# Per-sample dot-product matmuls in four column groups, resident gather indices, and staged slots placed by ScalarE

## The chip, the cores and the metric

The kernel runs on one core of a Trainium2 chip. The metric is the device time of one execution in microseconds (us). The engines are PE (TensorE), DVE (VectorE), ACT (ScalarE), POOL (GpSimd) and SP (SyncE, which here only issues transfers). Each engine runs its own instructions in order and waits on semaphores.

## The reference: what is computed

This is the top of a recommendation model for 2048 samples. Each sample has a dense vector of 128 numbers and 26 embedding rows of 128 numbers, one from each of 26 tables, chosen by its 26 indices. The 27 vectors are multiplied with each other, and the 351 products of different vectors go into a small network together with the dense vector:

```
combined = concatenate([dense[:, None, :], embeddings], axis=1)        # 2048 x 27 x 128
inter    = einsum('bfd,bgd->bfg', combined, combined)                   # 2048 x 27 x 27
z        = concatenate([dense, inter[:, iu, ju]], axis=1)               # iu < ju: 351 pairs
h        = concatenate([z, dense], axis=1)
h        = maximum(h @ W_top1 + b_top1, 0)                              # 607 -> 512
h        = maximum(h @ W_top2 + b_top2, 0)                              # 512 -> 256
y        = h @ W_top3                                                   # 256 -> 1
```

Everything is float32.

## The kernel before

**Tiles.** The samples are cut into 8 pairs (`i` = 0 to 7) of two tiles (`u` = 0, 1) of 128 samples. For each tile the array `feat[:, u, p, f]` is built: 128 partitions are the vector's 128 numbers, `p` is the sample, and `f` one of 32 slots, of which 27 (`F`) hold vectors and the last five are zero. Slots lie next to each other in memory, so the step from one sample to the next is 32 numbers.

**Where the slots come from.** Slot 0 is the dense vector and slots 1 to 7 are seven small tables (`SELECTED`). For these, DVE makes a one-hot matrix from the indices (`make_onehot`, line 625), PE multiplies it with the table, which sits in SBUF in two parts (`pick`, line 413: 16 matmuls for a table and 256 samples), and ACT copies the result into `staged` (`keep_pick`, line 824). DVE then copies all eight slots of a tile from `staged` to `feat` (`place_staged`, line 651). The other 19 slots are gathered: POOL issues one indirect DMA a slot and tile (`fetch`, line 337), 304 in all, which brings 128 rows of 512 bytes, chosen by a column of `idx`. In the last pair two of the selected tables are gathered too (`late_rows`). The gathered slots are in six groups (`GROUP_SIZES` 4, 4, 4, 4, 2, 1). PE transposes each group to PSUM (`turn_rows`, line 375), and DVE (ACT for the first tile) copies it from there to `feat` (`place_rows`, line 658; `place_first_rows`, line 818).

**The indices.** `idx` holds one tile's indices for each `u`. SP loads the next pair's (`load_ids`, line 226, called from `next_ids`) once the last group of the tile before has landed. In SP's list this comes behind what stands ahead of it: in the start these are the loads of the seven tables, the later ones of which wait for DVE, and a broadcast of the indices for the one-hot matrices (line 230).

**Dot products.** `gram_blocks(i, u, c)` does 32 samples (a chunk), four chunks a tile. One matmul takes four samples: its weights are the 123 columns from the first slot of the first sample to the last used slot of the fourth, and its moving side the 4 x 27 slots of the same samples, so it computes 123 x 108 products of which the four 27 x 27 blocks on the diagonal are wanted. ACT takes these blocks out of PSUM to `gram` with four copies a chunk, one for each group of 32 partitions (`keep_grams`, line 810). The chunks alternate between two PSUM banks; a chunk waits until ACT has finished with the one before the last.

**After that.** DVE transposes `gram` in 32 x 32 blocks to `z` (lines 665, 666) and collects the 351 products of each sample in `pairs` (line 671), PE turns `pairs` (line 403), DVE copies it to `zt` (line 676), and the layers follow (lines 426, 428, 445), with ACT and DVE taking their results.

**The order.** It is written out by hand for every engine. `pair(i)` on PE mixes the dot products of pair `i`, the layers of pair `i - 1` and the picks and turned rows of pair `i + 1`. The functions `pair(i)` on DVE and ACT follow it. POOL's gather of a group waits until PE has turned the same group of the tile that used the buffer before (`pool.wait_ge(turned, ...)`, line 352). In the start, before its first `pair`, PE turns the rows of tile (0, 0) between the picks (lines 469 to 474). DVE places the staged slots of the tile (i + 1, 0) as the last thing ahead of `make_z(i, 1)`, and PE needs them for `gram_blocks(i + 1, 0, 0)`.

Of the kernel before, what the change touches and what calls it, by code (L numbers as in the profile page):

```python
# [43 lines left out]
GM = P - SUB + F  # L44
# [63 lines left out]
def tower(nc, dense_t, ids_fetched, ids_selected, tables, w1_pairs, w1_dense, w2, w3, b1, b2, out):  # L108
# [9 lines left out]
    with ExitStack() as ctx:  # L118
# [22 lines left out]
        idx = sb("idx", [P, 2, NF + NL], I32)  # L141
# [23 lines left out]
        gram_ps = psum("gram_ps", [P, 2, GB * P])  # L165
# [5 lines left out]
        ids_in = [sem(f"ids_in{u}") for u in range(2)]  # L171
# [12 lines left out]
        pool_passed = sem("pool_passed")  # L184
        sp_passed = sem("sp_passed")
# [38 lines left out]
        def _(sp):  # L224
            def load_ids(i, u):
                sp.dma_start(idx[:, u, :], ids_fetched[bass.ds(i * N + u * P, P), :])\
                    .then_inc(ids_in[u], 16)
# [16 lines left out]
            load_ids(0, 0)  # L244
# [3 lines left out]
            load_ids(0, 1)  # L248
# [9 lines left out]
            last_group = 16 * (GROUPS[-1][1] - GROUPS[-1][0])  # L258

            def next_ids(i, u):  # L260

                sp.wait_ge(rows_in[u][NG - 1], i * last_group + last_group)
                sp.sem_inc(sp_passed, 1)
                load_ids(i + 1, u)

            def next_dense(i):
                sp.wait_ge(staged_taken, i * 2 + 2)
                sp.sem_inc(sp_passed, 1)
                load_dense(i + 1)

            def next_ids_b(i):
                sp.wait_ge(onehot_done, (i + 1) * NS)
                sp.sem_inc(sp_passed, 1)
                load_ids_b(i + 2)

            def pair(i):
                next_ids(i, 0)
                next_dense(i)
                next_ids(i, 1)
                sp.wait_ge(hidden, i * C1)  # L280
                sp.sem_inc(sp_passed, 1)
# [13 lines left out]
            next_ids(0, 0)  # L295
# [7 lines left out]
            next_ids(0, 1)  # L303
# [23 lines left out]
        def _(pool):  # L327
# [7 lines left out]
            def fetch(to, u, n, table, landed):  # L335

                pool.indirect_dma_start(to, None, tables[table],  # L337
                                        bass.IndirectOffsetOnAxis(ap=idx[:, u, n:n + 1], axis=0))\
                    .then_inc(landed, 16)

            def fetch_tile(i, u, first=False, last=False):

                pool.wait_ge(ids_in[u], i * 16 + 16)
                if not first and not last:
                    pool.sem_inc(pool_passed, 1)
                if last:
                    for n in range(NL):
                        fetch(late_rows[:, u, n, :], u, NF + n, LATE[n], late_in[u])
                for g, (a, b) in enumerate(GROUPS):
                    if not first:  # L350

                        pool.wait_ge(turned, i * (2 * TURNS) + (u * TURNS + g + SKIPPED + 1))
                        if not last:
                            pool.sem_inc(pool_passed, 1)
                    for s in range(a, b):
                        fetch(rows[:, u, s - S0, :], u, s - S0, FETCHED[s - S0], rows_in[u][g])
# [10 lines left out]
        def _(pe):  # L367
# [11 lines left out]
            def gram_blocks(i, u, c, last=False):  # L379
# [235 lines left out]
        def _(dve):  # L615
# [24 lines left out]
            def place_late(u):  # L640

                dve.wait_ge(late_turned, u + 1)
                dve.tensor_copy(feat[:, u, :, S0 - NL:S0].rearrange("d p s -> d s p"),
                                pick_bank[:, 0:NL * P].rearrange("d (s p) -> d s p", p=P)).then_inc(late_taken, 1)

            def place_staged(i, u, last=False):

                slots = S0 - NL if last else S0
                dve.wait_ge(pick_taken, i * NS + (slots))
                dve.wait_ge(staged_in, i * 16 + 16)  # L650
                dve.tensor_copy(feat[:, u, :, 0:slots].rearrange("d p s -> d s p"),  # L651
# [279 lines left out]
```

## Time and profile before

| what | value |
|---|---|
| median of 3 runs | 437.93 us (435.21 to 438.33) |
| profiled execution, its own time | 437.81 us |
| its span in the profile | 436.0 us |
| mean granted TensorE clock | 0.965 of 2.4 GHz |
| busy: PE | 359.6 us (82%) |
| busy: POOL | 303.3 us (70%) |
| busy: DVE | 292.4 us (67%) |
| busy: ACT | 190.3 us (44%) |

The profile is of one execution. The span goes from its first to its last recorded instruction; the execution's own time is 1.8 us longer. PE stands for matmul records and PEld for records of weight loads, which overlap. A float32 matmul has two records of each. The end of a matmul record is modelled, so records of one burst overlap each other, and the pace of a burst is read from the starts of its first and last record. Busy time is a sum over stages that are limited by different things, so it does not alone name a bound.

### The profile page before, as it was taken

What the parts mean: (1) busy time and instruction counts of PE and PEld (TensorE: products, weight loads), DVE (VectorE), ACT (ScalarE), POOL (GpSimd) and SP (SyncE); (2) the same over time, 40 slices, a digit from 0 to 9 for tenths busy, and PEclk for the clock granted to TensorE, in tenths of its full rate; (3) what the DMA queues carried; (4) which work ended last, traced back from release to release, by engine and by line L of the source; (5) the groups of instructions that cost most, each with busy time, mean ns of one, the idle gap of its engine ahead of it and who ended that gap; (6) DMA issues with size and microseconds to landing.
All of it is one profiled execution on the core that took longest, in us unless ns stands there. A gap on an engine that the chain in (4) does not pass through costs nothing.

```text
span 436.0 us, 7181 instructions
## 1 busy us (share of the span) xinstructions
PE 359.6 (82%) x2661; PEld 336.7 (77%) x2661; DVE 292.4 (67%) x673; ACT 190.3 (44%) x360; POOL 303.3 (70%) x315
## 2 busy tenths in 40 slices
PE   0067579999799979799789989699799979789787
PEld 0056579889699968699689978699698969689676
DVE  3168869967966796387956886387966796256322
ACT  2025327358154635238144634228163725435081
POOL 6777637777777777777777777777777777777200
PEclk9997889999999999899999999899999999979899
DMA  4654526373164225522263225512163222212100
GB/s 108 120 175 158 153 67 185 108 112 83 51 100 105 56 55 93 110 53 61 56 117 85 62 55 83 117 49 67 53 113 94 57 55 68 55 50 54 36 2 1
DMA packets 24134, 35.72 MB, mean 82 GB/s; under 512 B 7858, under 2 KB 17690, under 8 KB 24100
## 3 DMA queue, kind: packets, MB, share of 16 engines
q0 software_dynamic: 9856, 20.20, 23.1%
q1 hardware_dynamic: 14244, 15.06, 11.9%
q8 instruction: 21, 0.34, 0.3%
q14 instruction: 13, 0.11, 0.1%
HBM read 35.24 MB, written 0.01 MB: 81 GB/s over the span
## 4 chain that ended last, share of the span: by engine, by line
POOL 32%; PE 24%; DMA 17%; issue 11%; DVE 7%; ACT 5%; SPq 3%; POOLq 0%; DVEq 0%; ACTq 0%
POOL rows L337 31%; DMA rows<-tbl,idx 9%; PE gram_ps L390 9%; DMA feat<-tbl 8%; PE pick_ps L413 7%; ACT gram L810 4%; DVE onehot L625 4%; PE mlp_ps L445 2%; PE turn_ps L375 2%; SPq L241 2%; PE mlp_ps L426 2%; DVE feat L658 1%; PE pick_ps L445 1%; POOL late_rows L337 1%; PE mlp_ps L428 1%
## 5 line engine op out<-in xcount | busy, mean ns | idle before, releaser
L337 POOL DMA_INDIRECT rows<-tbl,idx x304 | 298.7, 983 | 101.9 <-issue 87.8
L810 ACT ACTIVATE gram<-gram_ps 27x216 f32<-27x216 f32 x256 | 140.6, 549 | 111.1 <-PE gram_ps L390 108.4
L413 PE MATMUL pick_ps<-onehot,parts 125*128 125x256 f32 x864 | 121.6, 297 | 32.3 <-DVE onehot L625 17.9
L413 PEld LDWEIGHTS pick_ps<-onehot,parts 125*128 125x128 f32 x864 | 111.8, 202 | 37.3 <-issue 24.3
L625 DVE TENSOR_SCALAR onehot<-ids_b,row_id 125x256 fp32r<-125x256 int32 x432 | 131.8, 377 | 10.1 <-DMA ids_b<-ids_selected 10.1
L658 DVE COPY feat<-turn_ps 128x512 f32<-128x512 f32 (+1 forms) x90 | 75.5, 859 | 85.2 <-PE turn_ps L375 84.8
L390 PE MATMUL gram_ps<-feat 128*123 128x108 f32 x1024 | 122.1, 275 | 3.7 <-ACT gram L810 1.8
L390 PEld LDWEIGHTS gram_ps<-feat 128*123 128x123 f32 x1024 | 117.9, 191 | 7.0 <-ACT gram L810 2.5
L375 PE MATMUL turn_ps<-ident,rows 128*128 128x128 f32 x304 | 50.5, 283 | 36.2 <-DMA rows<-tbl,idx 29.1
L375 PEld LDWEIGHTS turn_ps<-ident,rows 128*128 128x128 f32 x304 | 37.2, 146 | 41.7 <-issue 21.4
L824 ACT ACTIVATE staged<-pick_ps 128x256 f32<-128x256 f32 x54 | 20.6, 382 | 58.1 <-PE pick_ps L413 57.5
L426 PE MATMUL mlp_ps<-zt,w1z 117*128 117x256 f32 (+1 forms) x180 | 41.6, 367 | 1.0 <-ACT h L830 1.0
L426 PEld LDWEIGHTS mlp_ps<-zt,w1z 117*128 117x128 f32 x180 | 30.9, 191 | 4.0 <-ACT h L830 1.2
L665 DVE STREAM_TRANSPOSE z<-gram 128x864 f32<-128x864 f32 x16 | 17.1, 1068 | 18.6 <-ACT gram L810 18.6
L445 PE MATMUL mlp_ps<-w2s,h 128*128 128x256 f32 x112 | 28.2, 397 | 0.0
L830 ACT ACTIVATE h<-mlp_ps,b1s 128x256 f32<-128x256 f32 (+1 forms) x30 | 13.8, 459 | 29.7 <-PE mlp_ps L428 29.4
L445 PEld LDWEIGHTS mlp_ps<-w2s,h 128*128 128x128 f32 x112 | 21.5, 201 | 2.6
L834 ACT ACTIVATE parts<-z 125x1024 fp32r<-125x1024 f32 x7 | 7.4, 1057 | 34.3 <-DVE z L632 34.3
L651 DVE COPY feat<-staged 128x1024 f32<-128x1024 f32 (+1 forms) x16 | 16.5, 1033 | 4.2 <-ACT staged L824 4.2
L428 PE MATMUL mlp_ps<-zt,w1d 128*128 128x256 f32 (+1 forms) x60 | 17.1, 366 | 0.0
L676 DVE COPY zt<-turn_ps 117x384 f32<-117x384 f32 x16 | 13.6, 848 | 1.1 <-PE turn_ps L403 1.1
L632 DVE TENSOR_SCALAR z<-feat 125x1024 uint32<-125x1024 uint32 x7 | 5.3, 755 | 11.9 <-DMA feat<-tbl 11.8
(38 smaller groups left out, 116.4 us busy)
## 6 DMA issues: line engine op xcount, KB each, us to landing
ids_b<-ids_selected SPq DMA_DIRECT2D x8, 875.0 KB
rows<-tbl,idx POOLq DMA_INDIRECT x304, 3.0
feat<-tbl SPq DMA_DIRECT2D x7, 500.0 KB
staged<-dense_t SPq DMA_DIRECT2D x8, 128.0 KB, 2.4
zt<-dense_t SPq DMA_DIRECT2D x8, 128.0 KB, 2.3
w1z<-w_pairs SPq DMA_DIRECT2D x3, 234.0 KB
w1ab<-w_dense SPq DMA_DIRECT2D x2, 256.0 KB
w2s<-w SPq DMA_DIRECT2D x2, 256.0 KB, 2.8
```

Source lines behind the costliest of these rows:

```text
L337: pool.indirect_dma_start(to, None, tables[table], bass.IndirectOffsetOnAxis(ap=idx[:, u, n:n + 1], axis=0))\
L375: t = pe.transpose(turn_ps[:, bank, (s - a) * P:(s - a + 1) * P], rows[:, u, s - S0, :], ident[:, :])
L390: m = pe.matmul(gram_ps[0:GM, c % 2, k * P:k * P + QUADS * F] .rearrange("p (s g) -> p s g", s=QUADS), feat[:, u, j * QUADS:(j + 1) * QUAD ...
L413: m = pe.matmul(pick_ps, parts[:, o, q, c * D:(c + 1) * D], onehot[:, o % RING, c, :], start=(c == 0 and q == 0), stop=(c == CHUNKS - 1 an ...
L426: pe.matmul(ps[:, x], w1z[:, c, n * P:(n + 1) * P], zt[0:ZK, c, x], start=(c == 0), stop=False)
L428: pe.matmul(ps[:, x], w1d[:, n * P:(n + 1) * P], zt[:, ZC, x], start=False, stop=True).then_inc(hidden, 1)
L445: m = pe.matmul(ps, h1[:, c, u * P:(u + 1) * P], w2s[:, c, :], start=(c == 0), stop=(c == C1 - 1))
L625: t = dve.tensor_scalar(onehot[:, o % RING, c, :], ids_b[:, i % 2, o, :], row_id[:, c:c + 1], None, ALU.is_equal)
L658: dve.tensor_copy(feat[:, u, :, a:b].rearrange("d p s -> d s p"), turn_ps[:, turn_bank(u, g, first), 0:(b - a) * P] .rearrange("d (s p) -> ...
L665: dve.transpose(z[:, u, 0:F, :], gram[:, u, :, :])
L810: t = act.activation(gram[q, u, :, c * GB:(c + 1) * GB].rearrange("p g j -> p j g"), blocks[q, :, s * F:(s + 1) * F], ACT.Copy)
L824: act.activation(staged[:, 1 + o, :], pick_ps, ACT.Copy).then_inc(pick_taken, 1)
```

## The change

Three things are changed.

**The dot products** are done by one matmul a sample. Its weights are the sample's 32 slots, its moving side the 27 used ones, and its output goes to PSUM partitions 32 s to 32 s + 31, where s is the sample's place in its group of four. A chunk's results now lie in 8 x 27 columns of one bank, and ACT takes them out with one copy over 128 partitions. This copy, and those from `turn_ps` and `pick_bank` to `feat`, now run with the slot (or sample block) as innermost index of the destination, where they ran along the samples.

**The indices** of all 16 tiles stay in SBUF. Two transfers at the start bring them, and `next_ids` is gone, as are the semaphore increments `pool_passed` and `sp_passed`.

**The staged slots** are placed by ACT, between its other work, with the destination written along the slots. DVE waits for `low_done` in the start where it had placed the first tile.

```diff
-        idx = sb("idx", [P, 2, NF + NL], I32)
+        idx = sb("idx", [P, 2 * NP, NF + NL], I32)
-        gram_ps = psum("gram_ps", [P, 2, GB * P])
+        gram_ps = psum("gram_ps", [P, 2, 512])
...
-            def load_ids(i, u):
-                sp.dma_start(idx[:, u, :], ids_fetched[bass.ds(i * N + u * P, P), :])\
-                    .then_inc(ids_in[u], 16)
+            def load_ids(k, tiles):
+                sp.dma_start(idx[:, tiles, :], ids_fetched[:, tiles, :]).then_inc(ids_in[k], 16)
...
-            load_ids(0, 0)
+            load_ids(0, slice(0, 1))
+            load_ids(1, slice(1, 2 * NP))
             load_table(0)
             load_ids_b(0)
             load_table(1)
-            load_ids(0, 1)
...
             def pair(i):
-                next_ids(i, 0)
                 next_dense(i)
-                next_ids(i, 1)
                 sp.wait_ge(hidden, i * C1)
-                sp.sem_inc(sp_passed, 1)
                 load_zt(i)
...
             def fetch_tile(i, u, first=False, last=False):
-                pool.wait_ge(ids_in[u], i * 16 + 16)
-                if not first and not last:
-                    pool.sem_inc(pool_passed, 1)
+                t = i * 2 + u
+                pool.wait_ge(ids_in[min(t, 1)], 16)
...
                 for k in range(GB):
-                    j = c * GB + k
-                    m = pe.matmul(gram_ps[0:GM, c % 2, k * P:k * P + QUADS * F]
-                                  .rearrange("p (s g) -> p s g", s=QUADS),
-                                  feat[:, u, j * QUADS:(j + 1) * QUADS, :].rearrange("d s f -> d (s f)")[:, 0:GM],
-                                  feat[:, u, j * QUADS:(j + 1) * QUADS, 0:F],
-                                  start=True, stop=True)
+                    for s in range(QUADS):
+                        p = (c * GB + k) * QUADS + s
+                        m = pe.matmul(gram_ps[s * SUB:(s + 1) * SUB, c % 2, k * F:(k + 1) * F],
+                                      feat[:, u, p, :], feat[:, u, p, 0:F], start=True, stop=True)
...
             def place_rows(i, u, g, first=False):
-                dve.tensor_copy(feat[:, u, :, a:b].rearrange("d p s -> d s p"),
+                dve.tensor_copy(feat[:, u, :, a:b],
                                 turn_ps[:, turn_bank(u, g, first), 0:(b - a) * P]
-                                .rearrange("d (s p) -> d s p", p=P)).then_inc(turn_taken, 1)
+                                .rearrange("d (s p) -> d p s", p=P)).then_inc(turn_taken, 1)
...
             def keep_grams(i, u, c):
-                blocks = gram_ps[:, c % 2, :].rearrange("p (j x) -> p j x", j=GB)
-                for s in range(QUADS):
-                    q = slice(s * SUB, s * SUB + F)
-                    t = act.activation(gram[q, u, :, c * GB:(c + 1) * GB].rearrange("p g j -> p j g"),
-                                       blocks[q, :, s * F:(s + 1) * F], ACT.Copy)
+                t = act.activation(gram[:, u, :, c * GB:(c + 1) * GB],
+                                   gram_ps[:, c % 2, 0:GB * F].rearrange("p (j g) -> p g j", j=GB), ACT.Copy)
...
+            def place_staged(i, u, last=False):
+                slots = S0 - NL if last else S0
+                act.wait_ge(pick_taken, i * NS + slots)
+                act.wait_ge(staged_in, i * 16 + 16)
+                act.activation(feat[:, u, :, 0:slots],
+                               staged[:, 0:slots, u * P:(u + 1) * P].rearrange("d s p -> d p s"), ACT.Copy)\
+                    .then_inc(staged_taken, 1)
...
+            place_staged(0, 0)
+            act.wait_ge(feat_zero, 2)
+            place_staged(0, 1)
             def pair(i, before_last=False):
                 keep_grams(i, 0, 0)
+                place_staged(i, 1)
                 keep_grams(i, 0, 1)
...
                     keep_pick(i + 1, 6)
+                place_staged(i + 1, 0, last=before_last)
...
-        "ids_fetched": ids[:, FETCHED + LATE],
+        "ids_fetched": ids[:, FETCHED + LATE].reshape(-1, P, NF + NL).transpose(1, 0, 2),
```

The old `place_staged` of DVE, the same copy along the samples with the same waits, is removed from DVE's list wherever it stood. `place_late` and `place_first_rows` change as `place_rows` does.

## Rows read from the trace of the kernel before

**Rows 1.** The page, parts 1, 2 and 4: busy time, 40 slices, chain by engine.
```profile
PE 359.6 (82%) x2661; PEld 336.7 (77%) x2661; DVE 292.4 (67%) x673; ACT 190.3 (44%) x360; POOL 303.3 (70%) x315
...
POOL 6777637777777777777777777777777777777200
...
POOL 32%; PE 24%; DMA 17%; issue 11%; DVE 7%; ACT 5%; SPq 3%; POOLq 0%; DVEq 0%; ACTq 0%
```

**Rows 2.** Timeline of POOL: start us, us, line, operation, count [idle before it, releaser].
```profile
60.91 2.10 POOL L337 DMA_INDIRECT rows<-tbl,idx  x1 [8.51 <-DMA idx<-ids_fetched]
199.25 1.57 POOL L337 DMA_INDIRECT rows<-tbl,idx  x1 [0.30 <-issue]
...
387.23 1.21 POOL L337 DMA_INDIRECT rows<-tbl,idx  x1 [0.30 <-issue]
...
406.21 0.94 POOL L337 DMA_INDIRECT rows<-tbl,idx  x1 [0.30 <-PE turn_ps L375]
```

**Rows 3.** Timeline from 30 to 62 us, of SP's queue and of PE.
```profile
36.34 17.64 SPq L226 DMA_DIRECT2D idx<-ids_fetched  x1
...
48.85 0.28 PE L375 MATMUL turn_ps<-ident,rows 128*128 128x128 f32 x1
```

**Rows 4.** Windows, PE's busy time: start:end, length, busy (records), clock, DMA share, GB/s.
```profile
0.00:60.00 60.00, 25.47 (x135) 0.89 0.51 136
...
118.00:363.00 245.00, 221.49 (x1687) 0.99 0.36 77
```

**Rows 5.** Waits of PE from 60 to 436 us: total us, times, longest us.
```profile
PE turn_ps L375 <- DMA rows<-tbl,idx: 16.0, 9, 4.0
PE pick_ps L413 <- DVE onehot L625: 8.6, 7, 1.5
PE turn_ps L375 <- DVE feat L658: 7.1, 6, 1.2
```

**Rows 6.** Groups by form: names, out<-in shapes, count | busy us, mean ns | idle before.
```profile
L810 ACT ACTIVATE gram<-gram_ps 27x216 f32<-27x216 f32 x256 | 140.6, 549 | 111.1 <-PE gram_ps L390 108.4
...
L390 PE MATMUL gram_ps<-feat 128*123 128x108 f32 x1024 | 122.1, 275 | 3.7 <-ACT gram L810 1.8 <-issue 1.1 <-DVE feat L658 0.7
...
L658 DVE COPY feat<-turn_ps 128x512 f32<-128x512 f32 x60 | 62.6, 1044 | 72.6 <-PE turn_ps L375 72.5
...
L375 PEld LDWEIGHTS turn_ps<-ident,rows 128*128 128x128 f32 x304 | 37.2, 146 | 41.7 <-issue 21.4 <-DMA rows<-tbl,idx 18.3
...
L671 DVE COPY pairs<-z 128x351 f32<-128x351 f32 x16 | 12.8, 800 | 0.5
...
L834 ACT ACTIVATE parts<-z 125x1024 fp32r<-125x1024 f32 x7 | 7.4, 1057 | 34.3 <-DVE z L632 34.3
...
L612 PEld LDWEIGHTS mlp_ps<-ident,y 128*16 128x16 f32 x1 | 0.1, 88 | 1.4 <-DVE h2w L707 1.4
```

**Rows 7.** Chain of waits in order of time: start us, us on the chain, line.
```profile
284.05 1.72 PE gram_ps L390 x16
...
290.88 1.73 PE mlp_ps L445 x8
```

**Rows 8.** Timeline from 349.95 to 350.08 us: turned rows, then a pick's first pair.
```profile
349.78 0.49 PE L375 MATMUL turn_ps<-ident,rows 128*128 128x128 f32 x3
...
350.00 0.19 PEld L413 LDWEIGHTS pick_ps<-onehot,parts 125*128 125x128 f32 x1
350.02 0.36 PE L413 MATMUL pick_ps<-onehot,parts 125*128 125x256 f32 x1
```

**Rows 9.** Timeline from 239 to 241.5 us: a pair's last pick taken and placed.
```profile
239.64 0.38 ACT L824 ACTIVATE staged<-pick_ps 128x256 f32<-128x256 f32 x1 [2.31 <-PE pick_ps L413]
...
240.06 1.06 DVE L651 COPY feat<-staged 128x1024 f32<-128x1024 f32 x1
...
241.28 0.48 PE L390 MATMUL gram_ps<-feat 128*123 128x108 f32 x3
```

**Rows 10.** Timeline from 400 to 437 us: the last tile's dot products on PE and ACT.
```profile
411.73 3.69 PE L390 MATMUL gram_ps<-feat 128*123 128x108 f32 x32
...
413.79 8.71 ACT L810 ACTIVATE gram<-gram_ps 27x216 f32<-27x216 f32 x16 [10.39 <-PE gram_ps L390]
```

More of the change, by code:

```diff
@@ L43 @@
 QUADS = P // SUB
-GM = P - SUB + F
 ROWS = 1000
@@ L168, in tower @@
         mlp_ps = psum("mlp_ps", [P, 512])[:, 0:N]
-        ids_in = [sem(f"ids_in{u}") for u in range(2)]
+        ids_in = [sem(f"ids_in{k}") for k in range(2)]
         rows_in = [[sem(f"rows_in{u}_{g}") for g in range(NG)] for u in range(2)]
@@ L302, in _ @@
             load_w1z(2)
-            next_ids(0, 1)
             sp.dma_start(w1ab[:, 0, :], w1_dense[0]).then_inc(w1ab_in, 16)
@@ L352, in fetch_tile @@
                         pool.wait_ge(turned, i * (2 * TURNS) + (u * TURNS + g + SKIPPED + 1))
-                        if not last:
-                            pool.sem_inc(pool_passed, 1)
                     for s in range(a, b):
-                        fetch(rows[:, u, s - S0, :], u, s - S0, FETCHED[s - S0], rows_in[u][g])
+                        fetch(rows[:, u, s - S0, :], t, s - S0, FETCHED[s - S0], rows_in[u][g])
             for u in range(2):
@@ L642, in place_late @@
                 dve.wait_ge(late_turned, u + 1)
[L643 to L651, printed above, removed]
-                                staged[:, 0:slots, u * P:(u + 1) * P]).then_inc(staged_taken, 1)
+                dve.tensor_copy(feat[:, u, :, S0 - NL:S0],
+                                pick_bank[:, 0:NL * P].rearrange("d (s p) -> d p s", p=P)).then_inc(late_taken, 1)
             def place_rows(i, u, g, first=False):
@@ L698, in _ @@
                     make_low(o, tables_s[o % STAGES], leading[o % 2])
-            place_staged(0, 0)
+            dve.wait_ge(low_done, NS)
             dve.memset(feat[:, 1, :, F:SUB], 0.0).then_inc(feat_zero, 1)
@@ L713, in pair @@
                 place_pairs(i - 1, 1)
-                place_staged(i, 1)
                 make_onehot(i + 1, 0)
@@ L740, in pair @@
                 place_rows(i + 1, 0, 5)
-                place_staged(i + 1, 0, last=before_last)
                 make_z(i, 1)
@@ L745, in _ @@
             dve.sem_inc(second_taken, 1)
-            place_staged(0, 1)
             place_rows(0, 1, 0, first=True)
@@ L771, in _ @@
             place_rows(1, 0, 5)
-            place_staged(1, 0)
             make_z(0, 1)
@@ L779, in _ @@
             i = NP - 1
-            place_staged(i, 1, last=True)
             place_rows(i, 1, 0)
@@ L817, in place_first_rows @@
                 act.wait_ge(turned, group_turn(0, 0, g) + (rows_free + 1))
-                act.activation(feat[:, 0, :, a:b].rearrange("d p s -> d s p"),
+                act.activation(feat[:, 0, :, a:b],
                                turn_ps[:, turn_bank(0, g, True), 0:(b - a) * P]
-                               .rearrange("d (s p) -> d s p", p=P), ACT.Copy).then_inc(turn_taken, 1)
+                               .rearrange("d (s p) -> d p s", p=P), ACT.Copy).then_inc(turn_taken, 1)
+            def place_staged(i, u, last=False):
[5 more added lines that the diff above has]
+                    .then_inc(staged_taken, 1)
             def keep_pick(i, o):
@@ L884, in _ @@
             keep_grams(0, 1, 3)
+            place_staged(1, 0)
             act.wait_ge(mlp_in, 80)
@@ L890, in _ @@
             i = NP - 1
+            place_staged(i, 1, last=True)
             for c in range(GRAMS):
```

16 lines of the change are left out of this document (3 added, 13 removed).

## The prediction

> **What bounds the kernel now.** I read the shares of busy time and the slices first: PE is busy for 82% and POOL for 70%, and POOL's digit is a 7 in nearly all slices until the last three, which is the pattern of an engine that never waits but has a fixed gap between instructions. The chain of waits has both, POOL 32% and PE 24% [rows 1]. POOL's timeline shows why: a gather takes 0.94 us and 0.30 us of issue, 1.25 us in all, and the only wait above that gap in the whole run is 8.51 us at 60.91, for the indices of tile (1, 0) [rows 2]. So from 60.91 to the last gather at 406.21 POOL sets the pace. PE is close behind: in the steady stretch from 118 to 363 us it is busy 221.5 of 245 us [rows 4], and its own waits after 60 us are 16.0 us for gathered rows and 15.7 us for DVE [rows 5]. A pair of tiles takes 49 us on both. The change takes work from POOL's path and puts work on PE's, so both sums have to be made, against the profiled execution (437.8 us, span 436.0, and 1.8 around it; the median of 437.9 is the same).
>
> **POOL's path.** (a) The wait of 8.51 us goes, but for the gap of 0.30: **8.2 us**. The indices were late because their transfer stood in SP's queue from 36.34 for 17.64 us [rows 3], behind loads of tables. Nothing else holds that gather: PE had turned the last group of tile (0, 0) at 48.85 [rows 3], and POOL is ready at 52.4. (b) Some gathers take 1.2 to 2.1 us. Fifteen of these lie beside DVE's copy of the staged slots, SBUF to SBUF, from the one at 60.91 to the one at 387.23; the one at 199.25 took 1.57 [rows 2]. Their excess over 0.94 adds up to **8.7 us**. With the copy on ACT it should go: ACT's copies from SBUF to SBUF (1057 ns for 1024 columns [rows 6]) have no long gather beside them. (c) In the tail ACT needs 8.71 us for the last tile's sixteen copies and ends at 422.50, while PE began at 411.73 [rows 10]. With one copy a chunk of at most 0.55 us (216 columns, as one of the four takes now [rows 6]) the four chunks are paced by PE, 7.2 us by the sum below, and ACT ends 2.4 us earlier: **2.4 us**. The removed increments lay in gaps that read 0.30 with them and without: nothing. POOL's path gives 437.8 - 8.2 - 8.7 - 2.4 = **418.5 us**.
>
> **PE's path.** Now 16 pairs of load and matmul make a chunk in 1.72 us, 107.5 ns a pair [rows 7]. What sets this is the load: the stream of 108 columns, at the 216 ns that 256 columns take in the second layer (8 in 1.73 us [rows 7]), would be 91 ns. The new chunk has 64 pairs, each with a quarter of the weight columns (32 for 123) and of the moving ones (27 for 108). The trace has no burst of narrow pairs. Bounds: if all scales with columns, 107.5 x 32/128 = 27 ns for the load and 23 ns for the stream; if nothing scales, 107.5 ns. Two rows lie near the lower end. A load of 16 columns took 88 ns from start to end where one of 128 in the same kind of matmul took 146 [rows 6], so the part that isn't a fixed latency does shrink with columns. And at 350 us the last turning matmul (the third of a run that begins at 349.78 and lasts 0.49, each 0.27 long, so it starts at 350.00) is followed by a load at 350.00 and a matmul at 350.02 [rows 8]: a pair can be issued within 28 ns. I take **28 ns** a pair. A chunk is then 1.79 us, and 64 chunks 114.7 us for 110.1 now. Every ns more costs 4.1 us, for there are 4,096 pairs: this is the term on which all hangs.
>
> The rest of PE's path: it starts at 60 us with the first dot products (the tables set this, and the reordered index transfers move them by 1.5 us at most either way, taken as 0). Busy time after 60 us is 359.6 - 25.5 = 334.1. The idle time after 60 us is 41.9; 16.0 of it, for rows, belongs to POOL's path. The 15.7 us for DVE I halve to 7.9, since DVE loses the staged copies (2 a pair of 1.06 us [rows 9]) and the row copies of 1044 ns [rows 6] cost between that and some 690 (one ns a column and 0.16 fixed, if the step between columns is paid only on the written side); 10.2 us of others stay. New is a wait for ACT: the staged copy reads with a step of 1 KB at each element. Its cost lies between 1.06 us (as ACT's contiguous one) and 2.3 us (at the 800 ns for 351 columns of DVE's stepped copy [rows 6]); between them I take 1.8. DVE did it from 240.06 to 241.12 and PE began its dot products at 241.28 [rows 9]; on ACT it follows the last pick at 240.02 and ends at 241.9, 0.6 us late, seven times: 4.2 us. Behind it in ACT's list stand only the next tile's dot products, which wait for the same thing. The other staged copy of a pair stands behind one chunk and is wanted half a pair later: nothing, with ACT's 105 us saved on the blocks as cover. Sum: 60 + 334.1 - 110.1 + 114.7 + 7.9 + 10.2 + 4.2 = 421.0, **422.8 us** with the 1.8.
>
> The two paths are within 5 us of each other and wait for each other over two row buffers, so I add 2 us to the later: **425 us**, 2.9% faster. A pair must cost under 30 ns for a gain of over 1% (below 433.5) and over 32 for a loss of over 1% (above 442.3). One per cent either way is what a measurement of this kernel can tell from no change.
>
> **The rivals.**
>
> *The narrow load does not hide behind the stream.* Then a pair costs both, 28 + 23 = 51 ns, a chunk 3.3 us, and the time is 425 + 23 x 4.1 = **519 us**. It decides from 32 ns a pair on; the place is every chunk, and PE, with no idle time left, carries it all. Against it: now load and stream would be 107 + 91 = 198 ns in series, and a pair takes 107.5 [rows 7], so loads hide today although all of them use all 128 rows. For it: there is no run of pairs below 107 ns anywhere, and one pair at 28 ns after a wide matmul does not show that a row of 64 can be sustained. The Trainium skill ("TensorE: Matmul & The Clock Gate", Part 3, "The mechanism") says that a load overlaps a running matmul only where their row groups differ, though it also allows for loads into the background buffer. By the first reading the sum would be the 519 us; the 107.5 ns of today's pairs speak for the second.
>
> *The engine empties at each change of output width.* A matmul record of the dot products lasts 275 ns where they follow each other every 107.5 [rows 6, 7], so to run empty before going on costs up to 168 ns; twice a chunk, 128 times, that is 21 us: **446 us** (down to 425 where a boundary already has a wait). All matmuls are wide today, so the trace can't show it. The Trainium skill ("TensorEngine Tiling (Array Packing)", "Key Properties") has such a rule: changing the tiling mode drains the engine. It speaks against this change, and by it the time is this rival's.
>
> *Nothing scales.* A pair stays at 107.5 ns whatever its size: 425 + 79.5 x 4.1 = **751 us**. Against it is the short load of 16 columns.
>
> *The gains cancel.* A pair takes 30 to 32 ns, or the long gathers have another cause than the copy's engine (8.7 us back on POOL's path, 427 us) and PE is late on top: **438 us**.
>
> **Chances.** The forecast 0.43; load and stream in series 0.22; emptying 0.13; nothing scales 0.09; cancelling 0.13. Faster by over 1%: 0.43 and 0.02 of cancelling, 0.45. Within 1%: 0.11 of cancelling and 0.05 of emptying, 0.16. Slower: 0.22 + 0.08 + 0.09 = 0.39. The likeliest case alone has 414 (PE lighter, both ends of POOL's terms) to 433. The range has to take in the emptying and half of the series case: 414 to 521. It leaves out 0.09 for nothing scales, 0.09 of the series case and 0.02 below.
>
> **What would show it.** In the changed profile: 128 dot-product records in a chunk over 1.8 us from first to last start (3.3 for the series case, 6.9 for nothing scales), with the granted clock still near 1.0; a gap of some 0.2 us on PE at both ends of each chunk for emptying; POOL's first gather of tile (1, 0) at 52.4 with 0.30 before it, no gathers of 1.6 us, its last at about 388 to 392; the staged copy on ACT between 1.1 and 2.3 us, with a wait of PE of 0.6 us behind it once a pair; one ACT copy a chunk below 0.55 us. The forecast is wrong if the new pair is above 30 ns, or if POOL shows waits for turned rows, which would mean that PE alone sets the pace.

## The result: 4.4% faster, and the profile after

| | before | changed |
|---|---|---|
| median | 436.7 us (435.2 to 438.3) | 417.8 us (416.4 to 418.9) |
| profiled execution: time, span | 437.8, 436.0 | 417.0, 415.2 |

The ratio is 0.9565 with a 95% interval of 0.951 to 0.962. The forecast was 425 us in a range of 414 to 521: the direction and the range held, and the time came out 7 us below the forecast.

The page of the changed kernel, parts 1 and 3: busy time, and the queues that bring instructions.

```profile
PE 314.9 (76%) x5733; PEld 277.6 (67%) x5733; DVE 256.7 (62%) x657; ACT 99.3 (24%) x184; POOL 295.8 (71%) x315
...
q8 instruction: 45, 0.74, 0.8%
```

PE has twice the records and yet 45 us less of busy time [rows 1]. In the window of [rows 4], all columns (start:end, length, then busy us and records of PE, PEld, DVE, ACT and POOL, clock, DMA share, GB/s):

```profile
118.00:363.00 245.00, 201.62 (x3827) 177.98 (x3825) 159.81 (x425) 60.52 (x113) 185.28 (x197) 0.94 0.35 78
```

PE is busy 201.6 of the 245 us where it was busy 221.5, and the granted clock reads 0.94 where it read 0.99. Its waits from 60 us on, beside [rows 5]:

```profile
PE turn_ps L353 <- DMA rows<-tbl,idx: 34.0, 11, 6.3
PE gram_ps L369 <- issue: 10.5, 11, 2.1
PE turn_ps L353 <- DVE feat L626: 5.4, 7, 0.9
```

The wait for gathered rows has doubled: the engine that got faster now waits longer for the one that sets the pace. The 10.5 us that the view puts down to "issue" are two other things, which are taken apart below: waits for ACT's staged copy, and stops inside chunks. POOL's timeline, beside [rows 2]:

```profile
51.38 0.94 POOL L318 DMA_INDIRECT rows<-tbl,idx  x1 [0.30 <-issue]
52.63 1.30 POOL L318 DMA_INDIRECT rows<-tbl,idx  x1 [0.30 <-issue]
...
390.39 0.94 POOL L318 DMA_INDIRECT rows<-tbl,idx  x1 [0.30 <-issue]
```

The gather at 52.63 is the first of tile (1, 0), with the usual gap before it where 8.51 us stood. The last gather starts at 390.39 in place of 406.21, 15.8 us earlier. Behind it the tail has 24.8 us of span where it had 29.8. 15.8 + 5.0 is all of the span's 20.8 us. Of the 15.8, 8.2 are the wait. The rest is in the gathers: their time over 0.944 us each adds up to 4.5 us (12.0 before). Of the 12.0, 8.7 lay beside DVE's staged copies; beside ACT's there is none. The rest, most of it in the first 60 us, rose from 3.3 to 4.5.

The dot products, by form, beside [rows 6], with the copies that changed:

```profile
L369 PE MATMUL gram_ps<-feat 128*32 128x27 f32 x4096 | 57.0, 201 | 15.8 <-issue 10.5 <-ACT feat L787 2.5 <-DVE feat L626 2.3
...
L626 DVE COPY feat<-turn_ps 128x512 f32<-128x512 f32 x60 | 41.2, 686 | 98.4 <-PE turn_ps L353 98.4
...
L787 ACT ACTIVATE feat<-staged 128x1024 f32<-128x1024 f32 x14 | 27.7, 1989 | 0.2
L770 ACT ACTIVATE gram<-gram_ps 128x216 f32<-128x216 f32 x64 | 22.3, 350 | 107.6 <-PE gram_ps L369 106.2 <-issue 0.9
```

And one chunk in the timeline of PE (start, us, and so on), between wide matmuls:

```profile
235.39 0.60 PE L404 MATMUL mlp_ps<-zt,w1d 128*128 128x256 f32 x2
235.92 0.96 PE L369 MATMUL gram_ps<-feat 128*32 128x27 f32 x64
236.81 0.66 PE L353 MATMUL turn_ps<-ident,rows 128*128 128x128 f32 x4
```

64 matmul records (32 matmuls of two records each) take 0.96 us with the 0.20 of the last one: 0.76 / 63 = **12 ns a pair** of load and matmul records (median of the 64 chunks 0.754 us from first to last start, fastest 0.535). A chunk cost 1.72 us before.

The wait for ACT's staged copy, in the timeline at the start of a pair of tiles. The rows of POOL and DVE in it are used later:

```profile
227.33 1.89 PE L421 MATMUL mlp_ps<-w2s,h 128*128 128x256 f32 x8
...
227.83 2.01 ACT L787 ACTIVATE feat<-staged 128x1024 f32<-128x1024 f32 x1
...
228.84 0.94 POOL L318 DMA_INDIRECT rows<-tbl,idx  x1 [0.30 <-issue]
229.34 0.79 DVE L639 COPY pairs<-z 128x351 f32<-128x351 f32 x1
...
229.94 1.83 PE L369 MATMUL gram_ps<-feat 128*32 128x27 f32 x128 [0.72 <-issue]
```

PE has nothing left to do at 229.22, ACT's copy ends at 229.84, and PE's first dot product starts 0.10 us later. The view names "issue", but the same 0.10 us stands between the two in all five pairs from the third to the seventh, each with an idle time of 0.71 to 0.72 us. Where DVE makes the copy (dve_staged below), PE has no idle time at these places.

### The profile page after: what moved, and what is told of

Read it like the earlier page. It is cut to its first block, busy times and chain, and to the rows that moved or that the text cites. A ratio compares the mean times of both kernels' runs of the same rounds, so it can differ in the third digit from the quotient of the medians.

```text
span 415.2 us, 13014 instructions
## 1 busy us (share of the span) xinstructions
PE 314.9 (76%) x5733; PEld 277.6 (67%) x5733; DVE 256.7 (62%) x657; ACT 99.3 (24%) x184; POOL 295.8 (71%) x315
## 4 chain that ended last, share of the span: by engine, by line
POOL 30%; PE 25%; DMA 16%; issue 13%; DVE 11%; SPq 3%; ACT 0%; POOLq 0%; DVEq 0%
POOL rows L318 29%; DMA feat<-tbl 9%; DVE onehot L601 8%; DMA rows<-tbl,idx 7%; PE pick_ps L389 7%; PE gram_ps L369 6%; PE turn_ps L353 4%; PE mlp_ps L402 3%; PE mlp_ps L421 2%; SPq L237 2%; DVE feat L626 2%; PE pick_ps L421 1%; POOL late_rows L318 1%; PE mlp_ps L404 1%; PE turn_ps L379 1%
## 5 line engine op out<-in xcount | busy, mean ns | idle before, releaser
L318 POOL DMA_INDIRECT rows<-tbl,idx x304 | 291.2, 958 | 93.6 <-issue 88.7
L389 PE MATMUL pick_ps<-onehot,parts 125*128 125x256 f32 x864 | 126.5, 303 | 27.1 <-DVE onehot L601 13.6
L389 PEld LDWEIGHTS pick_ps<-onehot,parts 125*128 125x128 f32 x864 | 115.7, 206 | 32.2 <-issue 26.7
L626 DVE COPY feat<-turn_ps 128x512 f32<-128x512 f32 (+1 forms) x90 | 52.1, 590 | 113.5 <-PE turn_ps L353 113.5
L353 PE MATMUL turn_ps<-ident,rows 128*128 128x128 f32 x304 | 54.7, 300 | 51.8 <-DMA rows<-tbl,idx 46.4
L353 PEld LDWEIGHTS turn_ps<-ident,rows 128*128 128x128 f32 x304 | 38.3, 151 | 59.0 <-DMA rows<-tbl,idx 38.4
L369 PEld LDWEIGHTS gram_ps<-feat 128*32 128x32 f32 x4096 | 48.5, 116 | 31.5 <-issue 25.4
L369 PE MATMUL gram_ps<-feat 128*32 128x27 f32 x4096 | 57.0, 201 | 15.8 <-issue 10.5
L770 ACT ACTIVATE gram<-gram_ps 128x216 f32<-128x216 f32 x64 | 22.3, 350 | 107.6 <-PE gram_ps L369 106.2
L787 ACT ACTIVATE feat<-staged 128x1024 f32<-128x1024 f32 (+1 forms) x16 | 30.6, 1928 | 0.2
```

What stands on the lines that cost most here:

```text
L318: pool.indirect_dma_start(to, None, tables[table], bass.IndirectOffsetOnAxis(ap=idx[:, t, n:n + 1], axis=0))\
L353: t = pe.transpose(turn_ps[:, bank, (s - a) * P:(s - a + 1) * P], rows[:, u, s - S0, :], ident[:, :])
L369: m = pe.matmul(gram_ps[s * SUB:(s + 1) * SUB, c % 2, k * F:(k + 1) * F], feat[:, u, p, :], feat[:, u, p, 0:F], start=True, stop=True)
L389: m = pe.matmul(pick_ps, parts[:, o, q, c * D:(c + 1) * D], onehot[:, o % RING, c, :], start=(c == 0 and q == 0), stop=(c == CHUNKS - 1 an ...
L626: dve.tensor_copy(feat[:, u, :, a:b], turn_ps[:, turn_bank(u, g, first), 0:(b - a) * P] .rearrange("d (s p) -> d p s", p=P)).then_inc(turn ...
L770: t = act.activation(gram[:, u, :, c * GB:(c + 1) * GB], gram_ps[:, c % 2, 0:GB * F].rearrange("p (j g) -> p g j", j=GB), ACT.Copy)
```

## The experiments

Times are medians; each ratio is to the kernel before, run beside it on the same chip. Where the table says "one run", the kernel ran once, and its time has no interval. "Last gather" is the start of POOL's last one in the profile (before: 406.21; changed: 390.39).

| run | time, us | ratio (95% interval) | last gather |
|---|---|---|---|
| changed kernel | 417.8 | 0.957 (0.951 to 0.962) | 390.4 |
| ids_only | 429.4 | 0.981 (0.975 to 0.987) | 399.6 |
| staged_only | 434.9 | 0.995 (0.992 to 0.997) | 398.5 |
| gram_only | 432.7 | 0.991 (0.988 to 0.994) | 406.2 |
| dve_staged | 425.3 | 0.975 (0.972 to 0.978) | 396.0 |
| dve_staged_slots | 427.2 | 0.979 (0.976 to 0.983) | 397.4 |
| rows_along | 418.2 | 0.957 (0.953 to 0.962) | 389.7 |
| no_late | 411.0 | 0.941 (0.936 to 0.945) | 384.4 |
| no_late_mix | 410.0 | 0.939 (0.936 to 0.942) | 385.0 |
| same_group, one run | 420.5 | | 389.5 |
| two_groups, one run | 418.7 | | 388.9 |
| shift64, one run | 415.3 | | 390.0 |
| wide_load, one run | 1103.3 | | 918.5 |

### Each part alone

**ids_only**: to the kernel before,

```diff
-            load_ids(0, 0)
+            load_ids(0, slice(0, 1))
+            load_ids(1, slice(1, 2 * NP))
...
-                next_ids(i, 0)
-                next_ids(i, 1)
```

> The kernel before with the resident indices alone (two transfers at the start, the waits for the next indices gone). Theory, POOL sets the time: the wait of 8.51 us ahead of tile (1, 0) is gone, the last gather starts 8.2 us earlier (398.0) and the time is 437 - 8 = 429 us. Rival, PE sets the time: its own path of the kernel before adds up to some 422 us, but the waits between both engines eat half, 433 us or more, with gathers that wait for turned rows by more than the 0.30 us gap.

429.4 us, as the first theory has it. No wait on POOL is above 0.31 us behind the first gather, and the last gather is 6.6 us earlier; the missing 1.6 us are longer gathers (their excess is 13.7 us in this profile for 12.0). Only 0.3 us of that lies beside DVE's staged copies (9.0 for 8.7); the rest is in the first 60 us.

**staged_only**: to the kernel before, the changed kernel's `place_staged` on ACT in place of DVE's.

```diff
-                dve.tensor_copy(feat[:, u, :, 0:slots].rearrange("d p s -> d s p"),
-                                staged[:, 0:slots, u * P:(u + 1) * P]).then_inc(staged_taken, 1)
...
+                act.activation(feat[:, u, :, 0:slots],
+                               staged[:, 0:slots, u * P:(u + 1) * P].rearrange("d s p -> d p s"), ACT.Copy)\
+                    .then_inc(staged_taken, 1)
```

> The kernel before with the staged slots placed by ACT alone, dot products, indices and row copies as they were. Theory, the copy of DVE from SBUF to SBUF holds up gathers: no gather of 1.4 us or more beside the copy, the sum of gathers falls by 7 to 9 us, the time by the same, 429 us. Rival, gathers are long for another reason (landing rows, one-hot work): their sum stays at 298 us and the time within 1%, or 2 to 4 us longer since ACT needs 1.9 us for a copy and its four block copies a chunk are still there.

Both sides were partly wrong. Its gathers by form, against a total of 298.7 us in the kernel before:

```profile
L337 POOL DMA_INDIRECT rows<-tbl,idx x304 | 291.1, 958 | 101.7 <-issue 87.5 <-PE turn_ps L375 12.4 <-DMA idx<-ids_fetched 1.5
```

The sum fell by 7.6 us, no gather behind the start is above 1.35 us, and the last one starts 7.7 us earlier: the cause is the copy on DVE. Yet the time fell by 2.2 us only. PE's waits in its window from 118 to 363 us:

```profile
PE pick_ps L413 <- DVE onehot L625: 8.1, 6, 1.4
PE turn_ps L375 <- DVE feat L650: 5.9, 5, 1.2
PE gram_ps L390 <- issue: 3.6, 5, 0.7
```

There is no wait for gathered rows among them, where the kernel before had 9.4 us. PE still has its old work here, so it can't follow the earlier gathers, and the tail behind the last gather grows from 29.8 to 35.0 us. It also pays for ACT's copy: the 3.6 us of "issue" are five waits of 0.71 to 0.72 us that end 0.10 us after that copy does, and a wait of 4.4 us for it stands at 102 us. So the rival's doubt about ACT was right in part.

**gram_only**: to the kernel before, the matmul per sample and the one copy a chunk.

```diff
-                    m = pe.matmul(gram_ps[0:GM, c % 2, k * P:k * P + QUADS * F] ...
+                    for s in range(QUADS):
+                        p = (c * GB + k) * QUADS + s
+                        m = pe.matmul(gram_ps[s * SUB:(s + 1) * SUB, c % 2, k * F:(k + 1) * F],
+                                      feat[:, u, p, :], feat[:, u, p, 0:F], start=True, stop=True)
```

> The kernel before with the matmul per sample and the one copy per chunk alone. Theory, POOL sets the time: although PE's work falls by some 45 us (12 ns a pair seen in the changed kernel), only the tail behind the last gather gets shorter, by 5 us: 432 us, and the last gather starts at 406 as before. Rival, PE sets the time: it falls by a good part of the 45 us, below 415 us.

432.7 us, and the last gather starts at 406.22, as before to 0.01 us. PE waits for rows, from 60 us on:

```profile
PE turn_ps L374 <- DMA rows<-tbl,idx: 42.6, 15, 7.2
```

That is 16.0 us before. So 40 us of work taken off PE bring the tail's 4 us, and much of the rest turns into a longer wait for rows.

### What the copy on DVE does in the changed kernel

**dve_staged**: the changed kernel with `place_staged` on DVE as before.

```diff
-                place_staged(i, 1)            # in ACT's pair(i)
+                place_staged(i, 1)            # in DVE's pair(i), tensor_copy along the samples
```

> The changed kernel with the staged slots placed by DVE again, along the samples, as in the kernel before; the rest stays changed. Theory, POOL sets the time once PE has room: the long gathers are back (sum 7 to 8 us more), the last gather starts 7 to 8 us later and the time is 425 us, although the same part taken alone out of the kernel before gave 2 us. Rival, the part is worth what it gave alone: 420 us.

425.3 us: the part is worth 7.5 us here and was worth 2.2 alone. Its timeline shows the meeting:

```profile
182.07 1.41 POOL L318 DMA_INDIRECT rows<-tbl,idx  x1 [0.30 <-issue]
182.30 1.06 DVE L627 COPY feat<-staged 128x1024 f32<-128x1024 f32 x1
```

The gather that runs when the copy starts ends 0.47 us late. Excess of all gathers: 10.0 us for 4.5, with 6.0 beside the copies; the last gather is 5.6 us later, where 7 to 8 were expected. The other 2 us of the time lie in the tail and were not taken apart. The two settings differ in more than PE's room: in staged_only ACT also has its four block copies a chunk, in dve_staged's surroundings one. Which of the two makes the part worth more here was not separated.

**dve_staged_slots**: the same copy with the access of the changed kernel.

```diff
-                dve.tensor_copy(feat[:, u, :, 0:slots].rearrange("d p s -> d s p"),
-                                staged[:, 0:slots, u * P:(u + 1) * P])
+                dve.tensor_copy(feat[:, u, :, 0:slots],
+                                staged[:, 0:slots, u * P:(u + 1) * P].rearrange("d s p -> d p s"))
```

> The same with DVE's copy written along the slots and read with a step of 1 KB at each element. Theory A, any copy of DVE from SBUF to SBUF holds up the gathers: as many long gathers as in the run before, 425 us or more. Theory B, only the fast form of the copy does (1.03 ns for a column at a step of 128 bytes): this one takes 1.8 us or more on DVE, no gather is above 1.3 us, and the time is 418 us.

Of the two, this is theory A's result. Fifteen gathers are above 1.35 us, fourteen of them beside the copy:

```profile
183.00 1.67 POOL L318 DMA_INDIRECT rows<-tbl,idx  x1 [0.30 <-PE turn_ps L353]
183.24 1.31 DVE L627 COPY feat<-staged 128x1024 f32<-128x1024 f32 x1
```

With the longer copy (1249 ns for 1081) the gathers are longer too. Both orders do it, and ACT's copy of 1989 ns has no long gather beside it. But theory A says "any copy of DVE", and the traces contradict that: DVE's sixteen copies from `z` to `pairs` are SBUF to SBUF as well (351 columns, 802 ns), and in the changed kernel none of the 22 gathers beside them takes over 0.95 us; the copy at 229.34 above, beside the gather at 228.84, is one of them. So moving this copy off DVE takes the long gathers away, while which copies of DVE make them is open. The Trainium skill ("SBUF — State Buffer", "Who interferes with whom") has VectorE's copies in their two-port mode and GpSimd exclude each other, and ScalarE on ports of its own; the staged copies on DVE and on ACT agree, though no record names the mode.

**rows_along**: the changed kernel with DVE's row copies along the samples (1064 ns for 686).

```diff
-                dve.tensor_copy(feat[:, u, :, a:b], turn_ps[...].rearrange("d (s p) -> d p s", p=P))
+                dve.tensor_copy(feat[:, u, :, a:b].rearrange("d p s -> d s p"), turn_ps[...].rearrange("d (s p) -> d s p", p=P))
```

> The changed kernel with DVE's row copies along the samples as before (1044 ns in place of 686 for four slots). Theory: DVE is off the path but in the tail, so the time stays within 0.5% although DVE is busy 20 us more. Rival: the shorter row copies feed PE's turned rows and so POOL, and without them it is 3 to 6 us longer.

418.2 us against 417.8: no difference beyond the noise, with DVE busy 20 us more (277.3 for 256.7). The new order of the row copies is worth nothing here.

### What a narrow pair costs

**same_group** and **two_groups**: the changed kernel with the two inner loops turned round, or with two groups in alternation.

```diff
-                for k in range(GB):
-                    for s in range(QUADS):
+                for s in range(QUADS):        # two_groups: for h in range(2): for k ...: for s in (2h, 2h + 1)
+                    for k in range(GB):
```

> The changed kernel with the order inside a chunk turned round: eight matmuls in succession go to the same group of 32 partitions (and columns of the array) before the next group comes. Same count, same sizes, same result. Theory A, the 12 ns come from four column groups that work at the same time: a pair in the same group costs 27 ns (a quarter of 107.5) or more, up to 48 (four times 12), a chunk 1.7 to 3.1 us. Theory B, a narrow pair costs 12 ns by itself: the chunk stays at 0.75 us from first to last start. In A the time at 27 ns is that of the changed kernel within 1% (PE has some 45 us to spare), at 48 ns some 10 to 40 us longer.

> The changed kernel with two column groups in alternation (first the samples of groups 0 and 1, then of 2 and 3) in place of four. With one group a pair costs 27 ns, with four 12. Theory A, the loads of different groups run at the same time and the issue of two records each 6 ns is the floor: two groups give 27 / 2 = 13.5 ns, a chunk 0.87 us. Theory B, each group has its own cycle of 48 ns in rotation: two groups give 24 ns, a chunk 1.5 us. The time is that of the changed kernel within 1% in both.

Chunks in the timelines of same_group, then of two_groups:

```profile
220.46 0.60 PE L353 MATMUL turn_ps<-ident,rows 128*128 128x128 f32 x4
220.99 1.91 PE L369 MATMUL gram_ps<-feat 128*32 128x27 f32 x64
```

```profile
220.01 1.11 PE L370 MATMUL gram_ps<-feat 128*32 128x27 f32 x64
```

One group: 1.716 us from first to last start (median), 27.2 ns a pair, near 107.5 x 32/128 = 26.9. Two groups: 0.916 us, 14.5 ns. Four: 12.0 ns. So in one group a pair costs what its width says, pairs of different column groups overlap, and with four groups something else sets a floor. The clock points the same way: chunks that ran wholly at the lower level of 1.2 GHz have 23.8 ns a pair in two groups, and 13.3 ns (the fastest) in four. What the floor of four groups is was not tested. same_group is also a test of PE's sum: its window

```profile
118.00:363.00 245.00, 235.70 (x3769) 216.31 (x3768) 164.07 (x440) 58.27 (x111) 185.57 (x196) 1.00 0.35 79
```

has PE busy in 235.7 of 245 us, and from 60 us on PE never waits for gathered rows, so the 420.5 us are the length of PE's own path. The prediction's sum for that path gives 422.8 - 4.1 = 418.7 us at 27 ns a pair. POOL waits for no turned rows either, and its last gather starts at 389.5: the two paths are nearly equal here, and 38 us more on PE's path (383 us in the changed kernel by the same reading, its 417.0 less 34.0 of waits for rows) cost 2.7 us of time.

**wide_load**: each matmul loads 128 columns, the slots of four samples, so its products are not the wanted ones.

```diff
-                        m = pe.matmul(gram_ps[s * SUB:(s + 1) * SUB, ...], feat[:, u, p, :], feat[:, u, p, 0:F], ...
+                        w = min(p, P - QUADS)
+                        m = pe.matmul(gram_ps[:, ...], feat[:, u, w:w + QUADS, :].rearrange("d s f -> d (s f)"), feat[:, u, p, 0:F], ...
```

> The changed kernel with each of the 2048 matmuls loading 128 weight columns (four samples' slots) in place of 32 and writing all 128 partitions, with the same 27 moving columns. Its products are not the ones wanted. Theory A, the load's width sets a pair: 107 ns a pair as before, a chunk 6.8 us, PE alone sets the time, some 330 us more than the changed kernel (750 us). Theory B, a pair costs what its stream of 27 columns costs: the chunk stays below 2 us and the time within 2% of the changed kernel.

1103 us: A in kind, and far more in size. Two chunks in PE's timeline, and the windows (columns as above) from 118 to 363 us and of the second chunk alone:

```profile
302.81 8.94 PE L370 MATMUL gram_ps<-feat 128*128 128x27 f32 x64
...
345.01 13.69 PE L370 MATMUL gram_ps<-feat 128*128 128x27 f32 x64
```

```profile
345.00:360.00 15.00, 15.00 (x70) 14.73 (x69) 3.08 (x10) 0.35 (x1) 0.78 (x1) 0.50 0.02 5
...
118.00:363.00 245.00, 240.65 (x1304) 236.36 (x1303) 49.55 (x125) 20.13 (x37) 64.28 (x68) 0.62 0.10 24
```

The second chunk ran at a granted clock of 0.50, the 1.2 GHz level, at 213 ns a pair (13.44 us from first to last start); the fastest chunk has 124 ns, at a mean clock of 0.88. Taking it as a mix of both levels gives an estimate of 110 ns a pair at the full clock. Over the window the clock reads 0.62, so it was at the low level three quarters of the time, while PE was busy for 98% of it. The expectation had 107 ns at full clock throughout. POOL waits 529.8 us for turned rows, so here PE alone sets the pace.

### The stops inside chunks

Six gaps between the matmuls of a chunk are above 0.6 us in the changed kernel, up to 2.3 us, and inside a chunk PE waits for no semaphore. **shift64** puts 32 transposes in front.

```diff
             pe.wait_ge(ident_done, 1)
+            for _ in range(32):
+                pe.transpose(mlp_ps[:, 0:P], ident[:, :], ident[:, :])
```

> The changed kernel with 32 transposes more on PE at its very start, where it waits for tables (64 more records of load and matmul). Theory, the long stops of PE inside chunks are waits for its instructions, which come in blocks of 256 records: they stay at the same record numbers (192 above a multiple of 256), so they move by 32 matmuls: the stop of 2.3 us after the 41st matmul of the last chunk comes after the 9th, and the time is the same within 0.5%. Rival, the stops belong to the work at hand (a PSUM bank, a clock change, the copy of the chunk before): they stay at the same matmul.

The last chunks of both, changed kernel first:

```profile
395.83 2.37 PE L369 MATMUL gram_ps<-feat 128*32 128x27 f32 x233
400.32 0.39 PE L369 MATMUL gram_ps<-feat 128*32 128x27 f32 x23 [2.12 <-issue]
```

```profile
394.01 2.08 PE L369 MATMUL gram_ps<-feat 128*32 128x27 f32 x201
398.29 0.67 PE L369 MATMUL gram_ps<-feat 128*32 128x27 f32 x55 [2.20 <-issue]
```

The stop moves from behind the 233rd matmul record to behind the 201st, by the 32 that were added. Number all records of PE in the trace from 0, with loads, matmuls and semaphore instructions: the last one before the stop is number 11456 in both, and so in every kernel here with narrow matmuls except same_group. The long stops, in these numbers, are

```
changed      1216  1984  6336  9152  10688  11456     each = 192 + a multiple of 256
shift64      6592  10688  11456
no_late      6336  9152  10688  11456
```

The transfers on the instruction queue bring 16 KB each (45 of them, 0.74 MB, for 21 and 0.34 MB before), 64 bytes for each of 256 records. The traces also have the time of each transfer. In the changed kernel the one before the last stop runs from 397.69 to 399.04 us, and PE goes on at 400.32, 1.28 us after it ends; in shift64 it ends at 396.99 and PE goes on at 398.29, 1.30 us after. The ten profiles with narrow matmuls together have 40 such stops of 0.6 us and more inside chunks, and each ends 1.2 to 1.6 us after a transfer on the instruction queue does. At 27 ns a pair there is one such stop in the whole run, of 0.9 us. So these are waits for instructions, in stretches that use them faster than they come. In the changed kernel they cost time only in the tail, since no gather waits for PE.

shift64's time is 415.3 us, 0.6% below the changed kernel's, where at most 0.5% was expected. It ran once, the changed kernel's lowest time is 416.4, and the stop is as long as before, so the difference says nothing about the stops.

### Two versions that are faster than both

**no_late** picks the last pair's two tables on PE too, so POOL has 304 gathers for 308.

```diff
-LATE = SELECTED[5:]
+LATE = []
...
-                if not before_last:
-                    pick(i + 1, 5)
+                pick(i + 1, 5)
```

> The changed kernel with the last pair's two tables picked by PE as in the other pairs, not gathered: four gathers less on POOL (304 in all), two picks, two one-hot matrices more. Theory, POOL sets the time: 4 x 1.25 = 5.0 us less, 412.5 us. Rival, PE or DVE now have no room in the pair before the last: no change or more, with waits of PE for one-hot matrices.

411.0 us. The last gather starts 5.9 us earlier than in the changed kernel and the time is 6.8 us less, where 5.0 were expected: work moved off POOL onto PE turns into time. That PE's new room is what allows it is argued, for the same move was not run on the kernel before.

**no_late_mix** moves one set of wide matmuls between the last four chunks:

```diff
             gram_blocks(i, 1, 1)
+            pe.wait_ge(second_taken, i * 2)
+            layer1(i, 0, half=0, last=True)
             gram_blocks(i, 1, 2)
             gram_blocks(i, 1, 3)
-
-            pe.wait_ge(second_taken, i * 2)
-            layer1(i, 0, half=0, last=True)
```

> The kernel without the four late gathers (411 us), with the first layer's first four matmuls of the last tile moved between the second and the third of the last four chunks. Theory: the stop of 2 us in the last chunk is a wait for a block of instructions that four chunks in a row use up faster than it comes; the wide matmuls between give it 0.9 us, so the stop shrinks by about that and the time by 0 to 1 us: 410.5 us. Rival: the stop keeps its length and the moved matmuls add 0.9 us in front of the last products: 412 us.

410.0 us. The stop shrinks from 2.05 to 1.29 us between two starts, at the same record 11456, as the theory has it. But the two ratios (0.939 and 0.941) differ by less than their intervals are wide, so a gain in time is not shown.

## Why the prediction came out right, and the step that failed

**POOL's path** gave 418.5 us, and the time is 417.8 (417.0 in the profile). (a) 8.2 us for the wait: ids_only gave 7.7. (b) 8.7 us for the gathers beside DVE's copy: these are gone, but other gathers grew by 1.2, so that the gain is 7.5; dve_staged brings 6.0 back beside the copies. (c) 2.4 us in the tail: 5.0. It was sized with PE's chunks at 1.8 us each, 7.2 for four; from the first of them to the start of the last matmul are 4.7 us, 2.3 of them a stop. The chain from the first of these chunks to the end of ACT's last copy is 5.3 us for 10.8 [rows 10]. So the sum is near the time in part because (b) and (c) miss in opposite directions.

**PE's path** is where the sum failed, in one term: "I take 28 ns a pair". A pair costs 12. The argument for 28 ns was a load scaled by its width and a single pair issued that fast [rows 8]; it is right for one column group (27.2 ns in same_group) and leaves out that the four groups load and run at the same time, of which the wide matmuls gave no sign. At 4.1 us a ns this is 66 us of PE's path. Of these, some 15 come back as the change to narrow matmuls and back (10) and as stops and slow chunks (5). With the chunks as measured, 53.9 us from first to last starts and 11 around them, the sum is 60 + 334.1 - 110.1 + 65.0 + 18.1 + 4.2 + 1.8 = 373 us. The profile has 383, its 417.0 less the 34.0 of waits for rows. Nearly all of the difference is in the matmuls that did not change: the picks and turned rows are busy 9.1 us longer (181.2 for 172.1), with a granted clock of 0.93 over the run for 0.965. By either figure PE's path is 40 to 50 us shorter than the sum said, far below POOL's. Hence there is no wait between two equal paths, for which 2 us had been added, and the lower of the two sums was the time: the forecast of 425 took the wrong path as the later.

That the forecast held in spite of this is in part luck. Its rivals all make PE slower than 28 ns, none faster, and the range reaches only 4 us below the time. The miss on PE was on the side where it costs nothing, because POOL's path sets the time there, whatever PE saves beyond it. The same miss upwards, 16 ns more a pair, would have given 425 + 66 = 491 us by the prediction's own sum.

**The other terms.** The wait for the staged copy on ACT was right in kind and size. The copy takes 1.99 us (1.8 taken), and PE waits for it 0.7 us in each of five pairs, 3.6 in all, and once 2.5 us at 95.89, where 0.6 us seven times, 4.2, were taken. The view of waits shows only the 2.5 under the copy's name. It was paid out of PE's slack. Waits for DVE's copies and one-hot matrices: 5.4, 2.5 and 2.3, 10.2 us (7.9 taken). The row copies cost 686 ns (690 taken).

**The rivals.** Load and stream in series is out: 27 ns in one group is the load's part alone. Nothing scales is out by the same number. Emptying at a change of width is there, smaller than priced. The first narrow matmul starts 0.20 us behind a turning matmul where the kernel before had 0.11, and 0.31 behind a layer's where it had 0.22, so 0.09 us is lost going in. Going out, the next wide matmul starts 0.12 us after the last narrow one; in the kernel before the step was 0.11 us, a wide pair's own time, so it is open whether anything empties there. Both together, against 12 ns a pair, are 0.2 us at each of the 51 stretches of narrow matmuls, 10 us of PE's path where 21 had been priced, and paid out of PE's slack. The rule of the Trainium skill ("TensorEngine Tiling (Array Packing)", "Key Properties") agrees in kind going in. Cancelling is out, but the gains do not add up: alone the three parts gave 7.7, 2.2 and 4.5 us, 14.4, together 18.9. The difference of 4.5 us is near the 5.3 by which the staged part is worth more in dve_staged than in staged_only.

## What to carry to other kernels

Write down one sum for each engine that could set the pace, and take the later: here one sum was near the time and the other 40 us or more too high, and that did no harm because it was the path that did not set the time. PE's part alone, with 40 us less to do, gave 4.5. A term that was never measured needs a range on both sides, also towards the value that makes the change better. A part can be worth 2 us alone and 7.5 beside the others, so test it in both surroundings. When an engine gets room, move work onto it, as no_late does. Where a view puts an idle time down to "issue", look what ended just before it, at every place where it recurs.

## What the runs showed that was not expected

- Narrow float32 matmuls (32 weight columns, 27 moving, all 128 rows): 27.2 ns a pair in one column group, 14.5 in two, 12.0 in four (fastest chunk 8.5), against 107.5 for a pair of 123 and 108 columns.
- Such a stretch can outrun its instructions: 40 stops of 0.6 to 2.7 us in ten profiles, all at record numbers 192 above a multiple of 256 (two are counted one lower), each ending 1.2 to 1.6 us after a 16 KB transfer on the instruction queue.
- Of two kinds of DVE copy from SBUF to SBUF, the staged one (1024 columns, in either order) has gathers of up to 2.1 us beside it, and the one from `z` to `pairs` (351 columns) has none above 0.95 us.
- Copies with a step of 1 KB between the elements read, 1024 columns: 1989 ns on ACT (1057 without a step) and 1249 on DVE (1081 with the step of 128 bytes on the side written).
- A row copy out of PSUM is shorter when the step lies on the read side: 686 ns for 1044.
- In wide_load the granted clock was 0.62 of 2.4 GHz while PE was busy for 98% of the window; in same_group it was 1.00 at 96%.
